# A four-layer attention chain: PSUM banks by pair from tables, and a written-out order on every engine

**Profile.** The page is one execution under the profiler, slowest core; times in us unless marked ns, Lnnn a source line. Parts: engine busy times, 40 slices in busy tenths (PEclk is TensorE's granted clock), DMA queues, the critical chain, the costliest instruction groups (busy, mean ns, idle before and its releaser), DMA issues.

```text
span 185.3 us, 2843 instructions
## 1 busy us (share of the span) xinstructions
PE 168.0 (91%) x923; PEld 125.7 (68%) x923; DVE 146.6 (79%) x467; ACT 111.5 (60%) x309; POOL 40.2 (22%) x76
## 2 busy tenths in 40 slices
PE   7599999988998896999999999999999996986934
PEld 3499999863644563777787687777777784865722
DVE  0799778555557668899999999999999899677372
ACT  2244446343728676796796797877667767535351
POOL 4154323101011404214114114114114105001000
PEclk9999999999999999999999999999999999996999
DMA  5997000000000000000000001001001010010101
GB/s 169 314 399 271 0 0 0 0 4 0 2 0 0 0 4 0 2 0 2 4 30 27 2 0 60 2 0 57 4 0 57 0 40 20 2 57 2 57 0 57
DMA packets 4335, 7.60 MB, mean 41 GB/s; under 512 B 608, under 2 KB 1248, under 8 KB 4320
## 3 DMA queue, kind: packets, MB, share of 16 engines
q1 hardware_dynamic: 3888, 7.01, 10.6%
q10 hardware_dynamic: 432, 0.40, 0.7%
HBM read 5.32 MB, written 2.10 MB: 40 GB/s over the span
## 4 chain that ended last, share of the span: by engine, by line
PE 43%; DVE 40%; ACT 6%; DMA 3%; issue 3%; POOL 2%; SPq 1%; DVEq 0%; ACTq 0%; POOLq 0%
PE bank L412 4%; DVE q_parts L1060 4%; DMA x_all<-x 3%; DVE k_parts L1071 3%; PE bank L624 3%; DVE neg L1161 2%; PE bank L500 2%; PE bank L593 2%; PE bank L467 2%; DVE negmax L1172 2%; PE bank L395 2%; PE bank L387 2%; DVE negmax L1076 2%; PE bank L381 2%; PE bank L405 2%
## 5 line engine op out<-in xcount | busy, mean ns | idle before, releaser
L1336 POOL TENSOR_TENSOR probs<-exp,rcp 128x256 f32<-128x256 f32 x8 | 4.9, 613 | 57.0 <-DVE rcp L1039 57.0
L841 ACT ACTIVATE exp<-bank,negmax 128x256 f32<-128x256 f32 x16 | 7.4, 469 | 10.8 <-DVE negmax L1172 10.8
L356 PE MATMUL bank<-zeros 128*128 128x512 bf16 x37 | 10.7, 420 | 1.2 <-DVE zeros L901 1.2
L1353 POOL TENSOR_TENSOR rstd<-var,minus_half 128x2 f32<-128x2 f32 x8 | 5.5, 690 | 22.4 <-DVE var L1136 22.4
L719 ACT ACTIVATE gram<-bank 128x256 f32<-128x256 f32 x8 | 3.1, 384 | 10.3 <-PE bank L387 10.3
L601 PE MATMUL bank<-mats,probs 128*128 128x128 f32 x32 | 5.6, 302 | 3.9 <-DVE probs L1183 3.9
L412 PE MATMUL bank<-x_all,mix 128*128 128x256 f32 x32 | 8.4, 384 | 0.8 <-DVE mix L953 0.8
L624 PE MATMUL bank<-probs_T,vals 128*128 128x256 f32 x32 | 9.0, 407 | 0.0
L548 PE MATMUL bank<-probs_T,vals 128*128 128x256 f32 x32 | 8.3, 383 | 0.7 <-ACT probs_T L819 0.7
L609 PE MATMUL bank<-h,u 128*128 128x256 f32 x32 | 8.9, 400 | 0.0
L467 PE MATMUL bank<-y,proj_s 128*128 128x512 f32 x16 | 8.5, 611 | 0.3 <-ACT f L760 0.2
(11 more groups left out here) (190 smaller groups left out, 525.8 us busy)
## 6 DMA issues: line engine op xcount, KB each, us to landing
xT_all<-xT SPq DMA_DIRECT2D x8, 256.0 KB, 6.2
x_all<-x SPq DMA_DIRECT2D x7, 256.0 KB, 6.3
out<-out_all SPq DMA_DIRECT2D x7, 256.0 KB, 2.0
mats<-mats_dram SPq DMA_DIRECT2D x1, 704.0 KB, 8.3
mats<-mats_dram ACTq DMA_DIRECT2D x1, 320.0 KB, 4.3
x_all<-x SPq DMA_DIRECT2D x2, 128.0 KB, 3.0
out<-out_all SPq DMA_DIRECT2D x2, 128.0 KB, 1.7
mats<-mats_dram ACTq DMA_DIRECT2D x1, 64.0 KB, 3.1
```

Source lines behind the costliest of these rows:

```text
L356: pe.matmul(spare[:, :], zeros[:, 0:128], zeros[:, :], start=True, stop=True)
```

**Starting point.**

| | before |
|---|---|
| time, median of 2 runs | 190.2 us (189.76 to 190.64) |
| the profiled execution: its own time / its span | 187.14 us / 185.3 us |
| PE busy | 168.0 us (91%) |
| DVE busy | 146.6 us (79%) |
| ACT busy | 111.5 us (60%) |
| POOL busy | 40.2 us (22%) |
| mean granted TensorE clock | 0.991 |

**Task.**

```python
# layer 0: linear attention, 8 heads; BatchNorm over all images
q, k, v = proj(Wq), proj(Wk), proj(Wv)
k = softmax(k, axis=-2)
context = einsum('bhdn,bhen->bhde', k, v)
out = einsum('bhdn,bhde->bhen', q, context)
y = einsum('oc,bchw->bohw', Wo, out) + x
x = (y - mean(y, (0, 2, 3))) * rsqrt(var(y, (0, 2, 3)) + 1e-5) * gamma + beta
# layer 1: attention of 256 pixels to 64 max-pooled ones
f = conv1x1(x, Wf, bf); g = maxpool2x2(conv1x1(x, Wg, bg)); v = maxpool2x2(conv1x1(x, Wh, bh))
beta = softmax(einsum('bcn,bcm->bnm', f, g)); o = einsum('bcm,bnm->bcn', v, beta)
x = gamma * conv1x1(o, Wv, bv) + x
# layer 2: attention 256 to 256, 16 channels for queries and keys, queries centred
x = gamma[0] * einsum('bcm,bnm->bcn', v, softmax(einsum('bnc,bcm->bnm', qc, k) / 4)) + x
# layer 3: group norm (32 groups), attention 256 to 256 over 128 channels
h = group_norm(x, gn_scale, gn_bias)
x = x + einsum('oc,bcn->bon', wo, einsum('bij,bcj->bci', softmax(q.k * C**-0.5), v)) + bo
```

**Modification.** Each kind of product now has a table that names its bank for each of the eight pairs, out of all eight banks. A wait for a bank's earlier reader stands only for the pairs that need it. The loops over stages are replaced on PE, ACT, DVE and POOL by written-out lists of steps in an irregular order. Between engines: the second half of h and the copy of layer 3's first values move from DVE to ACT, the copy of layer 1's values from ACT to DVE. 37 filler products become 14. The last pair's y of layer 0 lies in two banks, and its statistics are read from there, ahead of its copy. Four products for layer 3's biases are made before the BatchNorm's result. The loads are issued in another order, some after waits for earlier ones; the second part of the matrices is loaded by SP instead of ACT.

```diff
-        K0, GRAM0, CTX_O0, MIX0, Y0, CTX0 = bank[0:2], bank[2], bank[3], bank[4], bank[5], bank[7]
-        PROJ1, VALS1, SCORE1 = bank[0], bank[1], bank[2]
-        SCORE2 = bank[3:5]
-        SCORE3, NORM3 = bank[5:7], bank[7]
+        KEYS0 = [banks_by_pair(0, 2, 4, 6, 1, 4, 7, 0), banks_by_pair(1, 3, 5, 0, 2, 3, 6, 6)]
+        PROJECT1 = banks_by_pair(6, 3, 5, 0, 4, 3, 1, 2)
+        SCORES2 = [banks_by_pair(3, 3, 7, 0, 3, 1, 5, 7), banks_by_pair(5, 0, 4, 4, 2, 2, 6, 1)]
+        SCORES3 = [banks_by_pair(3, 0, 3, 7, 4, 0, 6, 2), banks_by_pair(1, 1, 5, 6, 6, 1, 4, 0)]
...
@@ PE
-                if p >= 1:
-                    pe.wait_ge(f1_1_ready, p)
-                if p >= 1:
-                    pe.wait_ge(pooled1_ready, p)
-                pe.matmul(PROJ1[:, :], proj1_s[:, :], y0[:, p * PN:(p + 1) * PN], start=True, stop=True).then_inc(project1_done, 1)
+                if p == 6:
+                    pe.wait_ge(vals1_out_ready, 1)
+                pe.matmul(PROJECT1[p][:, :], proj1_s[:, :], y0[:, p * PN:(p + 1) * PN], start=True, stop=True).then_inc(project1_done, 1)
...
-            keep_clock(7, spare=bank[2])
+            keep_clock(3, spare=bias1_bank)
...
-            for s in range(NP + 6):
-                if s == 1:
-                    keep_clock(5, spare=bank[5])
-                if s == 3:
-                    keep_clock(4, spare=bank[5])
-                if s < NP:
-                    project1_of(s)
-                if s >= 6:
-                    transpose3_1_of(s - 6)
-                    attend3_0_of(s - 6)
...
+            project1_of(0)
+            layer2_biases()
+            project1_of(1)
+            project1_of(2)
+            pe.wait_ge(bias1_ready, 1)
+            project1_of(3)
...
+            scores1_of(0)
...
+            project1_of(4)
...
+            project1_of(7)
+            attend1_of(0)
...
+            attend2_0_of(7)
+            attend3_1_of(4)
+            transpose3_0_of(4)
+            group_mean3_of(6)
+            attend2_1_of(7)
+            attend3_0_of(4)
...
+            attend3_1_of(6)
+            keep_clock(1, spare=bank[6])
+            transpose3_1_of(7)
+            keep_clock(1, spare=bank[6])
+            transpose3_0_of(7)
+            attend3_1_of(7)
+            attend3_0_of(7)
@@ ACT
-            def vals1_out_of(p):
-                act.wait_ge(values1_done, p + 1)
-                act.activation(vals1[p % 2][:, :], VALS1[:, 0:C], ACT.Identity)
+            def h3_1_of(p):
+                act.activation(h3[p % 2][:, 1 * N:(1 + 1) * N], x3[p % 3][:, 1 * N:(1 + 1) * N], ACT.Identity, scale=scale3[p % 2][:, 1:2],
+                               bias=shift3[p % 2][:, 1:2]).then_inc(h3_1_ready, 1)
+            def vals3_0_of(p):
+                if p >= 2:
+                    act.wait_ge(attend3_0_done, p + 1 - 2)
+                act.wait_ge(values3_0_done, p + 1)
+                act.activation(vals3[p % 2][:, 0, :, :], VALUES3[0][p][:, 0:CH * CR].rearrange("p (j c) -> p j c", j=CH), ACT.Identity).then_inc(vals3_0_ready, 1)
@@ DVE
-            def h3_1_of(p):
-                dve.wait_ge(shift3_ready, p + 1)
-                dve.tensor_scalar(h3[p % 2][:, 1 * N:(1 + 1) * N], x3[p % 3][:, 1 * N:(1 + 1) * N], scale3[p % 2][:, 1:2], shift3[p % 2][:, 1:2],
-                                  ALU.mult, ALU.add).then_inc(h3_1_ready, 1)
-            def vals3_0_of(p):
-                dve.wait_ge(values3_0_done, p + 1)
-                dve.tensor_copy(vals3[p % 2][:, 0, :, :], VALUES3[0][:, 0:CH * CR].rearrange("p (j c) -> p j c", j=CH)).then_inc(vals3_0_ready, 1)
+            def vals1_out_of(p):
+                if p >= 2:
+                    dve.wait_ge(attend1_done, p + 1 - 2)
+                dve.wait_ge(values1_done, p + 1)
+                dve.tensor_copy(vals1[p % 2][:, :], VALUES1[p][:, 0:C]).then_inc(vals1_out_ready, 1)
```

More of the change, by code:

```diff
@@ L418, in _ @@
             pe.wait_ge(mats_in[0], 16)
-            for s in range(NP + 5):
-                if s < NP:
[L421 to L435, removed]
+            keys0_0_of(0)
@@ new lines, in _ @@
+            keys0_1_of(0)
+            keys0_0_of(1)
+            keys0_1_of(1)
+            keep_clock(1, spare=bank[7])
+            keys0_0_of(2)
+            keys0_1_of(2)
+            keep_clock(1, spare=bank[7])
+            keys0_0_of(3)
+            gram0_0_of(0)
+            keys0_1_of(3)
+            gram0_1_of(0)
+            keys0_0_of(4)
+            keys0_1_of(4)
+            context0_of(0)
+            gram0_0_of(1)
+            keys0_0_of(5)
+            gram0_1_of(1)
+            context_o0_of(0)
@@ new lines, in _ @@
+            keys0_1_of(5)
+            context0_of(1)
+            gram0_0_of(2)
+            mix0_of(0)
+            gram0_1_of(2)
+            context_o0_of(1)
+            keys0_0_of(6)
+            context0_of(2)
+            gram0_0_of(3)
+            residual0_of(0)
+            context_o0_of(2)
+            mix0_of(1)
+            gram0_1_of(3)
+            keys0_1_of(6)
+            mix0_of(2)
+            context0_of(3)
+            gram0_0_of(4)
+            residual0_of(1)
+            context_o0_of(3)
@@ new lines, in _ @@
+            values2_0_of(5)
+            values2_1_of(5)
+            project2_of(7)
+            transpose2_1_of(5)
+            group_var3_of(4)
+            values2_0_of(6)
+            values2_1_of(6)
+            transpose2_0_of(5)
+            scores2_1_of(6)
+            scores2_0_of(6)
+            transpose3_1_of(3)
+            transpose3_0_of(3)
+            values2_0_of(7)
+            values2_1_of(7)
+            attend3_1_of(3)
+            keep_clock(1, spare=bank[1])
+            project3_of(4)
@@ new lines, in probs3_T_1_of @@
+                act.activation(probs3_T[p % 2][:, 1, :], TRANSPOSED3[1][p][:, :], ACT.Identity).then_inc(probs3_T_1_ready, 1)
+            f1_0_of(0)
+            f1_1_of(0)
+            v1_of(0)
+            g1_out_of(0)
+            f1_0_of(1)
+            v1_of(1)
+            f1_1_of(1)
+            g1_out_of(1)
+            f1_0_of(2)
+            v1_of(2)
+            f1_1_of(2)
+            exp1_of(0)
+            f1_0_of(3)
+            g1_out_of(2)
+            f1_1_of(3)
+            exp1_of(1)
@@ new lines, in _ @@
+            g1_out_of(3)
+            probs1_T_of(0)
+            f1_0_of(4)
+            exp1_of(2)
+            f1_1_of(4)
+            v1_of(3)
+            probs1_T_of(1)
+            v1_of(4)
+            g1_out_of(4)
+            f1_0_of(5)
+            f1_1_of(5)
+            qk2_out_of(0)
+            exp1_of(3)
+            vals2_out_of(0)
+            qk2_out_of(1)
+            vals2_out_of(1)
+            v1_of(5)
+            f1_0_of(6)
+            probs1_T_of(2)
+            f1_1_of(6)
@@ new lines, in _ @@
+            g1_out_of(5)
+            exp2_0_of(0)
+            exp2_1_of(0)
+            probs1_T_of(3)
+            f1_0_of(7)
+            v1_of(6)
+            f1_1_of(7)
+            g1_out_of(6)
+            probs2_T_0_of(0)
+            exp1_of(4)
+            probs2_T_1_of(0)
+            exp2_0_of(1)
+            exp2_1_of(1)
+            qk2_out_of(2)
+            exp1_of(5)
+            v1_of(7)
+            vals2_out_of(2)
+            probs2_T_0_of(1)
+            g1_out_of(7)
+            probs2_T_1_of(1)
@@ new lines, in _ @@
+            probs1_T_of(4)
+            exp2_1_of(2)
+            exp2_0_of(2)
+            qk2_out_of(3)
+            vals2_out_of(3)
+            h3_0_of(0)
+            h3_1_of(0)
+            probs2_T_1_of(2)
+            exp1_of(6)
+            u3_out_of(0)
+            probs2_T_0_of(2)
+            vals3_0_of(0)
+            exp1_of(7)
+            exp2_1_of(3)
+            vals3_1_of(0)
+            exp2_0_of(3)
+            exp3_1_of(0)
+            exp3_0_of(0)
+            qk2_out_of(4)
@@ new lines, in _ @@
+            probs2_T_1_of(3)
+            h3_0_of(1)
+            h3_1_of(1)
+            vals2_out_of(4)
+            probs2_T_0_of(3)
+            probs3_T_1_of(0)
+            u3_out_of(1)
+            vals3_0_of(1)
+            probs3_T_0_of(0)
+            probs1_T_of(5)
+            probs1_T_of(6)
+            exp2_1_of(4)
+            exp2_0_of(4)
+            vals3_1_of(1)
+            exp3_0_of(1)
+            h3_0_of(2)
+            h3_1_of(2)
+            exp3_1_of(1)
+            probs2_T_1_of(4)
@@ new lines, in _ @@
+            u3_out_of(2)
+            probs3_T_0_of(1)
+            vals3_0_of(2)
+            probs2_T_0_of(4)
+            probs1_T_of(7)
+            probs3_T_1_of(1)
+            vals3_1_of(2)
+            exp3_1_of(2)
+            qk2_out_of(5)
+            exp3_0_of(2)
+            h3_0_of(3)
+            h3_1_of(3)
+            probs3_T_1_of(2)
+            qk2_out_of(6)
+            u3_out_of(3)
+            probs3_T_0_of(2)
+            vals3_0_of(3)
+            exp2_1_of(5)
+            vals3_1_of(3)
@@ new lines, in _ @@
+            vals3_1_of(4)
+            exp2_1_of(7)
```

(367 more changed lines are left out.)

1103 lines of the change are left out of this document (732 added, 371 removed).

**Predicted.** TensorE bounds only the middle of the three attention layers; 28 us of the 139 us chain are ramp and drain. Ramp -7, drain -5, layer 0 -2, less stage idle -2: 190.2 - 16 = 174.2 us, range 168 to 182.

**Effect.** Faster: a run takes 6.3% less time than it did.

| | before | after |
|---|---|---|
| time, median | 189.8 us (188.29 to 190.64, 10 runs) | 177.49 us (176.98 to 180.0, 11 runs) |
| ratio to before, 95% interval | | 0.937 (0.933 to 0.941) |
| the profiled execution: time / span | 187.14 / 185.3 us | 176.97 / 175.1 us |
| mean granted TensorE clock | 0.991 | 1.000 |
| PE, DVE, ACT busy | 168.0, 146.6, 111.5 us | 159.2, 143.4, 114.6 us |

The account below looks back on a forecast made before the run.

Parts of the forecast that it names:

- The gain lies in ramp and drain, the middle is bound by TensorE: Three attention layers: TensorE bounds only the middle (PE busy 19.87 of 20 us); 28 us over the 111 are ramp and drain.
- Drain -5 us: End of the kernel, where PE idles 5.1 us in the last 15 us: 5 us less, by interleaving layers 3 and 2.
- Ramp -7 us, idle time and fillers turned into work: Ramp of the attention layers: early project1 and overlapping neighbouring pairs replace PE idle time and filler products, 7 us less.
- Layer 0 and its transition -2 us: Layer 0 and its transition: three fillers ahead of the shift for seven, one order without bank waits, 2 us less.
- Less idle inside stages with a lighter VectorE, -2 us: Inside stages: DVE sheds net some 4 us of steps, which ACT, 60% busy, can take; less idle saves 2 us.
- Every product of a pair has its own bank, and the waits for the bank of the stage before mostly go: Pipelined stages: each product of a pair gets its own bank from eight, mostly removing waits between stages; no separate size.
- The strongest way to the other side: the lists stall VectorE and the clock falls, 197 us: Fixed order stalls queues, fewer fillers lower the ramp's clock: 2 us lost per pair, no drain gain, 197 us; slower 0.03.

**Why the prediction was right, and where its terms missed.**

The forecast was 174.2 us (168 to 182) from 190.2 us; the kernel after takes 177.49 us, ratio 0.937 (0.933 to 0.941). The main cause of the gain is the written-out order, which lets neighbouring pairs overlap in the ramp and in the drain; the eighth bank adds a smaller part. With free banks alone the kernel took 192.11 us (189.13 before); with banks, the new division of work and fewer fillers, but the old loops and the loads of before, 198.05 us. With the written-out order and the change's steps in layer 0 added, still with the loads of before, it took 174.76 us; with the change's own loads, 177.49 us. The order on the banks of before was not run.

- *The gain lies in ramp and drain, the middle is bound by TensorE.* Right for most of it. TensorE stood idle or ran fillers 28.0 us before and 21.3 us after: in the first 61 us of layers 1 to 3 it was 9.6 us and is 6.3, and after 140 us the idle time alone was 9.2 us and is 3.6. From 120 to 140 us TensorE is nearly as full as before (19.41 instead of 19.87 of 20 us).
- *Drain -5 us.* Right as TensorE's idle time (9.2 and 3.6 us). The forecast left out that the clock had sagged in the drain of the kernel before, to 0.55 from 168.5 to 172.3 us, after 2.1 us of idle time; that gave about 1.7 us more (an estimate from that stretch).
- *Ramp -7 us, idle time and fillers turned into work.* About twice too large. In the first 61 us of layers 1 to 3 TensorE idled 3.3 us and spent 6.3 us on 24 fillers before, 9.6 us; after, it idles 6.3 us, with no fillers: 3.3 us less. VectorE is now the full engine there, busy 38.65 of 40 us from 60 to 100 us. Nor were the fillers themselves worth time: without them the kernel before took 191.11 to 195.38 us instead of 187.08 to 190.13, as the mean granted clock sank to 0.85 and 0.91 in the ramp. The written-out order does without them: in its profiled execution the clock stayed at 1.00, though in five of the eleven timed ones it meant 0.981 to 0.99.
- *Layer 0 and its transition -2 us.* Wrong in sign: the first projection of layer 1 moved from 44.1 to 45.2 us. The forecast weighed fillers and banks and left out the loads, which the change makes wait for one another: pair 5's images were in at 16.06 us, and TensorE stood 3.5 us for images instead of 2.2. With the loads issued as before, the kernel took 174.76 us and the first projection came at 42.7 us, 1.4 us ahead of before. That is about the term, and about the forecast time.
- *Less idle inside stages with a lighter VectorE, -2 us.* Right in sign, somewhat small: with the three steps put back on their old engines the kernel took 181.37 us, 3.9 us more, and some 3 us more at the same mean clock of 0.99. A part of that is not VectorE's load but ScalarE's: with the copies of layer 1's values back on ScalarE, TensorE's scores of layer 1 waited 3.3 us for it instead of 0.9. In the old loops, together with free banks and without the fillers, the same move had TensorE wait 5.9 us for ScalarE's copies of layer 1's transposed probabilities, where it waited 1.9 us with the fillers left out alone.
- *Every product of a pair has its own bank, and the waits for the bank of the stage before mostly go.* The first half is not what the tables say: ten of the 25 products of pair 4 (of 0 to 7) take bank 4. The second is true and worth nothing by itself, as TensorE waited for banks hardly at all in the loops (0.4 us). What banks buy is the right to run ahead: with seven instead of eight the kernel took 181.29 us, 3.8 us more, of which 2 to 3 us remain at the same mean clock.
- *The strongest way to the other side: the lists stall VectorE and the clock falls, 197 us.* It did not come in the kernel after. The clock's half of it came in the old loops without fillers, 198.05 us at a mean clock of 0.946 to 0.965.

That the sum came near is in part luck: the ramp and layer 0 gave 3.7 and 3.1 us less than forecast, and the clock of the drain and the lighter VectorE gave more. The clock also lies between the two measures: the spans differ by 10.2 us and the medians by 12.3. The profiled execution of the kernel before had a mean clock of 0.991 and took 187.14 us, while its later executions had 0.964 to 0.991 and up to 192.43 us; the kernel after had 1.00 in six of eleven.

**What to carry to other kernels.**

Where several layers are pipelined and the middle is full, look for time in the ramp and the drain, and ask for each resource whether it limits how far one pair may run ahead of the next: here the written-out order made the gain and one bank less took 2 to 4 us of it away, while free banks without the order gained nothing (192.11 us against 189.13). Do not count fillers that stand in gaps as time to win unless real work takes their place. And read every line of a large change for what it does to the very first work: here the new issue of the loads, some waiting for others, gave back 2.7 us of it.

**What the runs showed of the hardware.**

Loads that wait for one another pay their whole landing time each time. Of the five loads of x at the head of the chain the first, of 128 KB, took 2.45 us, and the four of 256 KB took 3.46, 2.94, 2.88 and 3.11 us. With the loads that ran beside them they moved 174 GB/s from 8.8 to 21.9 us, where the loads issued at once moved up to 399 GB/s. The Trainium skill, DMA: Bandwidth & Descriptors, section "Anatomy of one DMA — SWDGE (gpsimd) path", puts a constant of about 2.0 us on each transfer beside bytes over 436 GB/s, most of it the wait for the last byte's receipt. An estimate by that page is 2.0 + 0.6 = 2.6 us for 256 KB. It is a fit for the GpSimd path, and these loads came from SP; the rows are 0.3 to 0.9 us longer, and agree in that twice the size takes far less than twice the time (2.45 us, and 2.88 to 3.46).

VectorE's steps took longer beside GpSimd's. Of the 40 steps that split layer 2's queries and keys, seven took over 0.52 us in the kernel after, and none did in the kernel before (0.48 us each). All seven ran beside a GpSimd product of probabilities; in the kernel before none of the 40 ran beside a GpSimd step. The longest (start, length, engine and work, kernel after):

```profile
84.67 0.61 POOL L2217 TENSOR_TENSOR probs<-exp,rcp 128x256 f32<-128x256 f32 x1
84.72 0.85 DVE L1697 TENSOR_SCALAR qk_high<-qk,high_bits 128x512 uint32<-128x512 uint32 x1
```

The three groups together grew by 1.5 us (8.2, 8.0 and 4.5 us instead of 7.6, 7.7 and 3.9). The Trainium skill, SBUF — State Buffer, section "SBUF: two separate sides", says that the port pair which the two engines share is taken as an exclusive lock for a whole instruction. The rows agree in kind, not in size: 0.85 us instead of 0.48 beside a GpSimd step of 0.61 us that began 0.05 us earlier, where a wait for that step's whole rest would have made 1.04 us; and three of the ten steps that ran beside one took no longer than alone (0.46 to 0.49 us). A new order changes which steps meet, and so also the durations.

The granted clock fell after stretches in which TensorE had idled: to 0.55 from 168.5 to 172.3 us in the kernel before, after 2.1 idle us of 2.5; to 0.53 from 54 to 60 us in the kernel before without its 24 fillers, after 2.3 idle us of 8. It meant 0.78 to 0.91 from 37 to 60 and from 60 to 80 us in the versions of the old loops whose ramp had no fillers. The idle time alone does not tell it: from 66 to 70 us the kernel after idled 1.6 us and stayed at 1.00, while with seven banks it idled 1.3 us and was at 0.50 from 68 us on. In the profile of the kernel after, with 14 fillers instead of 37, the clock was 1.00 throughout.
